# Sparse top-51 attention on one Trainium2 core: three counting rounds and one extra tile in place of four rounds

### What is the reference?

```python
B, S, HID = x.shape            # 8, 512, 128
H, D = 16, HID // 16           # 16 heads of 8
Q, K, V = heads(x @ Wq + bq), heads(x @ Wk + bk), heads(x @ Wv + bv)
scores = jnp.einsum('bhqd,bhkd->bhqk', Q, K) / np.sqrt(D)
k_keep = int(S * (1.0 - 0.9))  # 51
vals, idx = jax.lax.top_k(scores, k_keep)
sparse = jnp.zeros(...).at[rows, idx].set(vals)      # the others are 0, not -inf
attn = jax.nn.softmax(sparse, axis=-1)
out = jnp.einsum('bhqk,bhkd->bhqd', attn, V)
```

### Which lines change?

ROUNDS goes from 4 to 3, so 48 instead of 64 counts for each group. The level that GpSimd would have used in the fourth round is still computed, but only rows that missed are counted again, and only where a partition has exactly one missed row among its 16 tiles. `choose` (GpSimd) finds these rows and their new level; TensorE turns the selection, VectorE multiplies it into the queries, `join` (GpSimd) folds the four query blocks into one, TensorE makes one tile of scores from it, VectorE copies it, ScalarE counts it, and `close` (GpSimd) decides which rows are solved, which are flagged, and makes the work tile for a seventeenth MAX8. These parts stand at slots 13 to 15 of the step, and the flag sum of the next step waits for `close`. The counts are spread three to a slot, and those of a group begin at slot 12 of the step that makes its scores. All eight products for the upper work tiles now come ahead of `choose`.

```diff
-ROUNDS = 4
+ROUNDS = 3
+COUNTS = ROUNDS * TILES
+EARLY = 12
+PACE = COUNTS // SLOTS
...
             def _(pool):
+                pool.memset(score_k[:, :, :, :], 0.0).then_inc(s_zero, 1)
...
+                        wait(pool, s_cnt, COUNTS * group + COUNTS - TILES + j + 1)
+                        wait(pool, s_fin, (TILES + 1) * group + j - 7 if j >= 8 else (TILES + 1) * (group - 1) + 8 + j + 1)
...
+                    def fold(x, last):
+
+                        for w_ in (8, 4, 2):
                             wait_own()
+                            did(pool.tensor_tensor(several[:, 16 - 2 * w_:16 - w_], x[:, 0:w_], x[:, w_:2 * w_], ALU.add))
+                            x = several[:, 16 - 2 * w_:16 - w_]
+                        wait_own()
+                        did(pool.tensor_tensor(last[:, 0:1], x[:, 0:1], x[:, 1:2], ALU.add))
+
+                    def choose():
+
+                        wait(pool, s_cnt, COUNTS * g)
+                        wait(pool, s_sp, g - 2)
+                        wait_own()
+                        did(pool.tensor_scalar(err[:, :], cs[:, par, ROUNDS - 1, :], -0.5, S / 2 - AIM, ALU.mult, ALU.add))
+                        did(pool.tensor_scalar(count[:, par, 0:TILES], cs[:, par, ROUNDS - 1, :], -0.5, S / 2 + 0.25, ALU.mult, ALU.add))
+                        wait_own()
+                        did(pool.tensor_tensor(sq[:, :], err[:, :], err[:, :], ALU.mult))
+                        did(pool.tensor_tensor(move[:, :], err[:, :], sd[:, par, :], ALU.mult))
+                        wait_own()
+                        did(pool.tensor_scalar(wide[:, :], sq[:, :], 12.96, None, ALU.is_gt))
+                        fold(wide, single)
+                        wait_own()
+                        did(pool.tensor_scalar(single[:, :], single[:, :], 1.5, None, ALU.is_lt))
+                        wait_own()
+                        did(pool.tensor_tensor(sel[:, :], wide[:, :], single[:, 0:1].to_broadcast([P, TILES]), ALU.mult))
+                        wait_own()
+                        for h in range(2):
+                            did(pool.tensor_copy(sel_b[:, :, :, h, 0:ROWS],
+                                                 sel[:, :].rearrange("p (a h t) -> p a h t", a=2, h=2)[:, :, h, :].unsqueeze(3)
+                                                 .to_broadcast([P, 2, TB, ROWS])), s_sb)
...
+                    def join():
+
+                        wait(pool, s_qm, g)
+                        wait_own()
+                        did(pool.tensor_tensor(q_sel[0:HALF, :, 0:2, :], q_sel[0:HALF, :, 0:2, :], q_sel[0:HALF, :, 2:4, :], ALU.add))
+                        wait_own()
+                        did(pool.tensor_tensor(q_sel[0:HALF, :, 0, :], q_sel[0:HALF, :, 0, :], q_sel[0:HALF, :, 1, :], ALU.add), s_qf)
+
+                    def close():
+
+                        wait(pool, s_vc, g)
+                        wait_own()
+                        did(pool.tensor_scalar(err_v[:, :], cs_v[:, :], -0.5, S / 2 - AIM, ALU.mult, ALU.add))
...
+                        did(pool.tensor_tensor(fail[:, par, :], wide[:, :], plain[:, par, :], ALU.mult), s_cfin)
+                        wait(pool, s_fin, (TILES + 1) * (g - 1))
+                        pool.sem_inc(s_pass, 1)
+                        pool.tensor_tensor(score_v[:, :], side_v[:, :], score_v[:, :], ALU.mult).then_inc(s_vk, 1)
+
+                    if finals(g):
+                        for j in range(8, 12):
+                            under(j, 2)
                     if counts(g):
+                        update(g - 1, par, 0, 1)
...
+                        update(g - 1, par, 1, 1)
+                        for j in range(8):
+                            under(j, 1)
+                    if scores(g) and not (isinstance(g, int) and g == 0):
+
+                        wait_own()
+                        did(pool.tensor_copy(sd[:, new, :], m.sd[:, batch(0), r * TILES:(r + 1) * TILES]))
+                        wait_own()
+                        did(pool.tensor_scalar(nt[:, new, :], sd[:, new, :], -Z0, None, ALU.mult), s_nt)
+                    if counts(g):
+                        choose()
+                        join()
+                    if scores(g):
+                        update(g, new, 0, 0)
+                    if counts(g):
+                        close()
...
+                        if s == 13 and counts(g):
...
+                            wait(pe, s_sb, 2 * g)
+                            for pair in range(2):
+                                for t in range(TB):
+                                    mm = pe.matmul(cb[0:HALF, pair, t * P:(t + 1) * P],
+                                                   sel_b[:, pair, t, :, :].rearrange("p h c -> p (h c)")[:, 0:HALF], m.ident_b[:, :],
+                                                   start=True, stop=True)
+                            mm.then_inc(s_mu, 1)
+                        if s == 14 and counts(g):
+                            wait(pe, s_qf, g)
+                            for pair in range(2):
+                                mm = pe.matmul(cb[:, 0, :], q_sel[0:HALF, pair, 0, :], score_k[0:HALF, (r - 1) % 2, pair, :],
+                                               start=(pair == 0), stop=(pair == 1))
+                            mm.then_inc(s_vu, 1)
...
+                        if s < EARLY:
+                            if counts(g):
+                                for k in range(PACE):
+                                    tally(g - 1, (r - 1) % 2, PACE * (SLOTS - EARLY + s) + k)
+                        elif scores(g):
+                            for k in range(PACE):
+                                tally(g, r % 2, PACE * (s - EARLY) + k)
...
+                        if s == 15 and counts(g):
+                            wait(act, s_vcp, g)
+                            wait(act, s_nv, g)
+                            wait(act, s_vk, g - 1)
+                            act.activation(side_v[:, :], score_v[:, :], ACT.Sign, bias=level_v[:, 0:1], scale=-1.0,
+                                           accum_out=cs_v[:, 0:1]).then_inc(s_vc, 1)
...
+                        dve.max(ext[:, q, TILES, 1:9], score_v[:, :]).then_inc(s_fin, 1)
...
                     masks(g, 13)
+                    if counts(g):
+                        wait(dve, s_mu, g)
+                        dve.tensor_tensor(q_sel[0:HALF, :, :, :].rearrange("p a t n -> p a (t n)"), cb[0:HALF, :, :],
+                                          score_q[0:HALF, (r - 1) % 2, :, :], ALU.mult).then_inc(s_qm, 1)
                     if ends(g):
                         finish(g, r, batch)
                     masks(g, 14)
+                    if counts(g):
+                        wait(dve, s_vu, g)
+                        wait(dve, s_vk, g - 1)
+                        dve.tensor_copy(score_v[:, :], cb[:, 0, :]).then_inc(s_vcp, 1)
                     masks(g, 15)
```

More of the change, by code:

```diff
@@ L872, in search_attention @@
         move = sb("move", [P, TILES])
-        count = sb("count", [P, 2, TILES])
+        wide = sb("wide", [P, TILES])
+        gain = sb("gain", [P, TILES])
+        several = sb("several", [P, 16])
+        single = sb("single", [P, 1])
+        sel = sb("sel", [P, TILES])
+        sel_b = sb("sel_b", [P, 2, TB, 2, 64], BF16)
+        picked = sb("picked", [P, TILES])
+        nt_v = sb("nt_v", [P, 1])
+        level_v = sb("level_v", [P, 1])
+        cs_v = sb("cs_v", [P, 1])
+        err_v = sb("err_v", [P, 1])
+        sq_v = sb("sq_v", [P, 1])
+        ok_v = sb("ok_v", [P, 1])
+        solved = sb("solved", [P, 2, TILES])
+        plain = sb("plain", [P, 2, TILES])
+        q_sel = sb("q_sel", [P, 2, TB, P], BF16)
+        score_v = sb("score_v", [P, S])
+        side_v = sb("side_v", [P, S], BF16)
+        count = sb("count", [P, 2, TILES + 1])
         fail = sb("fail", [P, 2, TILES])
@@ L917, in search_attention @@
         LAG = 1
+        HALF = 64 + ROWS
+        OLD, NEW = 47, 6
         order = ["flag", "F0", "F1", "T"]
@@ L1023, in emit @@
                         sp.dma_start(vpq[:, p, :, :, :].rearrange("p t i c -> p (t i c)"), m.vp_store[batch(2), q]).then_inc(s_vld[p], 16)
+                    if not isinstance(g, int) or g + 1 < N:
+                        wait(sp, s_cu, TILES * g)
+                        wait(sp, s_vu, g)
+                        sp.sem_inc(s_pass3, 1)
+                        for_scores(batch(-1), (r + 1) % QUADS)
+                    if finals(g):
                         released(sp, g, "T")
@@ L1032, in _ @@
             def _(pool):
+                pool.memset(score_k[:, :, :, :], 0.0).then_inc(s_zero, 1)
                 pool.memset(one[:, :], 1.0).then_inc(s_init, 1)
+                pool.memset(sel_b[:, :, :, :, :], 0.0).then_inc(s_po, 1)
                 def emit(g, r, batch):
                     n = [0]
-                    base = 39 * (g - 1) + 1
-                    par = (r - 1) % 2
```

(141 more changed lines are left out.)

36 lines of the change are left out of this document (13 added, 23 removed).

### What did one profiled run look like?

One profiled execution on the slowest core, in us unless ns is written; L12 is line 12 of the kernel. 1 busy time (PEld: TensorE's weight loads), 2 busy tenths in 40 slices (PEclk: granted clock), 3 DMA queues, 4 the chain that ended last, 5 costly groups with the idle time before them and its releaser, 6 DMA issues. The chain is left out here.

```text
span 3797.9 us, 65581 instructions
## 1 busy us (share of the span) xinstructions
PE 2798.2 (74%) x16047; PEld 1144.3 (30%) x16047; DVE 2269.8 (60%) x4975; ACT 2442.0 (64%) x5574; POOL 945.4 (25%) x2074
## 2 busy tenths in 40 slices
PE   6888887997724677777667777776777746888877
PEld 4665655775400111111111111111111321222234
DVE  3554553333535667767777767767775435777755
ACT  2534433332349999999989999998996232656620
POOL 0000000001015544544544544544553010000000
PEclk8888888998755555555555555555555765999998
DMA  1000000000740100100101100101100053111100
GB/s 55 2 2 2 2 2 23 1 0 5 236 124 16 31 23 24 31 24 23 31 19 28 31 20 26 31 19 28 31 12 22 2 171 91 45 47 49 42 12 22
DMA packets 132818, 133.37 MB, mean 35 GB/s; under 512 B 16872, under 2 KB 115464, under 8 KB 132432
## 3 DMA queue, kind: packets, MB, share of 16 engines
q1 hardware_dynamic: 132432, 129.49, 11.9%
HBM read 73.73 MB, written 54.53 MB: 34 GB/s over the span
## 5 line engine op out<-in xcount | busy, mean ns | idle before, releaser
L1218 ACT ACTIVATE se_junk<-se_score,se_nt 128x512 bf16<-128x512 f32 x1536 | 1086.9, 716 | 52.6 <-DVE se_score L1253 37.7
L1056 POOL TENSOR_TENSOR se_work<-se_side,se_score 128x512 f32<-128x512 bf16 x512 | 585.8, 1169 | 250.9 <-DVE se_ext L1267 177.1
L1253 DVE TENSOR_SCALAR_CACHE_REDUCE se_score<-se_cb 128x512 f32<-128x512 f32 x512 | 347.4, 681 | 227.4 <-PE se_cb L1152 223.7
L1323 DVE TENSOR_SCALAR se_drop<-se_g_p 128x512 bf16<-128x512 f32 x512 | 351.6, 687 | 187.6 <-PE se_g_p L1171 181.8
L1180 PE MATMUL se_h_p<-se_drop,se_neg_i 128*128 128x512 bf16 x512 | 294.2, 575 | 225.7 <-ACT se_w L1230 225.6
L1171 PE MATMUL se_g_p<-se_stack_q,se_stack_k 54*128 54x512 bf16 x512 | 294.9, 576 | 209.0 <-DVE se_drop L1323 206.2
L1267 DVE MAX8 se_ext<-se_work 128x8 f32<-128x512 f32 x512 | 350.7, 686 | 123.2 <-issue 123.2
L1230 ACT ACTIVATE se_w<-se_h_p 128x512 f32<-128x512 f32 x512 | 303.0, 592 | 161.5 <-PE se_h_p L1181 159.5
L1633 DVE TENSOR_REDUCE dn_stat<-dn_s_p 128x1 f32<-128x512 f32 x512 | 324.0, 683 | 130.7 <-PE dn_s_p L1575 127.5
L1223 ACT ACTIVATE se_side<-se_score,se_level 128x512 bf16<-128x512 f32 x512 | 363.8, 727 | 0.0
L1613 ACT ACTIVATE dn_e<-dn_h_p 128x1024 f32<-128x1024 f32 x256 | 252.2, 1023 | 145.9 <-PE dn_h_p L1566 142.1
(11 more groups left out here) (307 smaller groups left out, 4524.0 us busy)
## 6 DMA issues: line engine op xcount, KB each, us to landing
parts<-ps_part SPq DMA_DIRECT2D x144, 128.0 KB, 2.3
se_stack_k<-parts SPq DMA_DIRECT2D x128, 96.0 KB, 2.6
parts<-pd_part SPq DMA_DIRECT2D x96, 128.0 KB, 2.4
v_store<-ps_v SPq DMA_DIRECT2D x8, 1024.0 KB, 4.5
se_vq<-v_store SPq DMA_DIRECT2D x32, 256.0 KB, 2.7
v_store<-pd_v SPq DMA_DIRECT2D x8, 1024.0 KB, 4.8
dn_vq<-v_store SPq DMA_DIRECT2D x32, 256.0 KB, 2.6
se_score_q<-parts SPq DMA_DIRECT2D x64, 96.0 KB, 2.3
```

Source lines behind the costliest of these rows:

```text
L1056: pool.tensor_tensor(work[:, j % 8, :], side[:, j, :], score[:, q, j, :], ALU.mult).then_inc(s_wk, 1)
L1218: act.activation(junk[:, n % 2, :], score[:, p, col, :], ACT.Sign, bias=nt[:, p, col:col + 1], accum_out=cs[:, p, rnd, col:col + 1]).then_ ...
L1253: dve.tensor_scalar(score[:, p, j, :], cb[:, j % 2, :], 1.0, LOW, ALU.mult, ALU.max, accum_out=rmax[:, p, j:j + 1]).then_inc(s_cf[j % 2], 1)
L1323: dve.tensor_scalar(drop[:, ch % 2, i, :], g_p[:, :], 0.0, None, ALU.is_lt).then_inc(s_mk, 1)
```

### How long did it take before?

| what | value |
|---|---|
| time, median of three runs | 3801.91 us (3798.95 to 3806.21) |
| time of the profiled execution | 3799.7 us |
| span of the profiled execution | 3797.9 us |
| busy over the span: PE / DVE / ACT / POOL | 74% / 60% / 64% / 25% |
| ScalarE busy in the sparse section (slices 12 to 30 of 40) | eight or nine tenths and more |
| granted TensorE clock there | five tenths of full speed |
| VectorE score copy L1253, mask L1323, MAX8 L1267, one of each | 681, 687, 686 ns |

### What was predicted before the run?

ScalarE bounds the search before; after, a ring through the new chain: 25 us plus 34 make 59 us, 1.6 more than now, about 50 us slower, plus a few for zeroing stacks. Likeliest 3855 us, range 3690 to 3960 us.

### Did it help?

Run time went up by 3.3%.

The changed kernel takes 3924.04 us (median of four runs, 3909.85 to 3939.71), the kernel before 3804.06 us beside it: a ratio of 1.0328 (95% interval 1.0305 to 1.0352), so 3.3% slower. The two profiled executions differ by 110 us (spans of 3908.1 and 3797.9 us). The flag operation of VectorE starts 32 times, so it marks 31 whole steps: they take 1865.6 us after and 1759.2 us before. Of the 110 us, 106 lie there and 4 outside. (The medians are 120 us apart: the profiled execution of the changed kernel is the fastest of its four.)

What follows compares the result with a forecast made beforehand.

Steps and rivals of the forecast that it cites:

- tile section: Stretch of a step from its first MAX8 to its last; forecast at 34 us.
- ScalarE would have time to spare: ScalarE, busy 53.4 us a step, loses 16 counts (11.5 us), gains one, and is left with about 43 us.
- a ring through the chain: Dependency loop through the extra tile's chain into the next step's first MAX8, forecast to hold the step at 59 us.
- the growth of the ring: Forecast ring of 59 us, 1.6 us more than the present step, hence about 50 us slower.
- the chain and branch: From a step's last MAX8 to the next step's first, including 3.8 us idle at the branch; forecast at 25 us.
- the present step: Step of the kernel before, taken as 57.4 us from 334 products, 20.9 steps of 16.
- the sum: Added estimates: 25 us from last MAX8 to next first, plus 34 from first to last, a ring of 59 us.
- The turn, the product, `join` and the extra score tile: Chain term for TensorE's turn, VectorE's product, `join` and the extra score tile, put at 6 us together.
- 31 us of its own: VectorE's 16 MAX8, 16 copies and 12 masks between first and last MAX8, at 0.69 us each.
- an update that GpSimd reaches late: Update that GpSimd reaches only after the fourth MAX8; one reason for taking 34 us from first MAX8 to last.

### Why the forecast of a slowdown was right and its size was not

The main cause: the chain of the extra tile (choice of rows on GpSimd, turn, score tile, count, close) begins only behind the last MAX8 of a step, and the next step's flag sum, branch and first MAX8 wait for its end. With it the kernel takes 3924 us; with three rounds and no extra tile, and no row flagged, 3606 us, at the same tile section of 31.8 us. From the last MAX8 to the next first it is 27.3 us with the chain, 19.3 us without, and 21.8 us in the kernel before.

- **That ScalarE would have time to spare, and that this would not shorten the step, was right.** ScalarE's busy time fell from 1116 to 871 us in 1200 us, but its wait for the exponential's input rose from 71 to 258 us in the same stretch.
- **That a ring through the chain would set the step was right.** Moving only the extra count ahead of one exponential started it 1.9 us earlier and made each step 1.7 us and the kernel 64 us shorter, with the same work on every engine.
- **The step that failed is the growth of the ring: 1.6 us a step was forecast, and the profiles show 2.7.** In the new ring the chain and branch were put at 25 us and take 27.3; the tile section was put at 34 us and takes 31.85. That their sum of 59 us was met (59.1) was luck: the two errors nearly cancelled. But the present step was taken as 57.4 us, an average that held two slow steps with flagged tiles; without these it is 56.7 us at the median, so the difference was too small. In means over all steps without a flagged tile, from flag to flag, it is 58.9 us against 56.2; these 2.7 us over 31 steps are 83 of the 106 us by which the steps grew, where about 50 were forecast.
- **Why the chain is longer than the sum.** The turn, the product, `join` and the extra score tile were put at 6 us and take 7.4, because `join` stands behind the rest of `choose` on GpSimd: from the end of VectorE's product to the end of `join` 3.9 us pass, though its two operations take 1.15 and 0.67 us.
- **Why the tile section is shorter.** The forecast gave VectorE 31 us of its own there, at 0.69 us for each of 44 operations, and let ScalarE stall for an update that GpSimd reaches late. In the trace these rows last 0.69 us but follow each other every 0.60 us, so VectorE is busy for 27.0 of the 31.85 us, and the wait for that update is 5.9 us in 20 steps. The section lost 3.1 us, from 34.94 us before; VectorE's waits for TensorE's score products fell by 3.0 us a step, and TensorE's own waits for ScalarE's exponentials from 149 to 95 us in 1200. That the relief of ScalarE did this fits these waits, but no run isolated it.
- **Left out of the sum: the fallback.** The forecast gave it nothing. Three rounds and one spare tile flag four tiles where four rounds flagged two. The excess of the steps with flagged tiles over the mean of the others rose from 16 to 39 us, so they give the other 23 of the 106 us. The two new ones lie in one group. With each recounted row taken as solved they stayed and the other two vanished; so the new ones come from partitions in which more than one row missed, which the spare tile cannot serve. With no tile flagged the kernel took 3883 us.
- **One reading of the experiments failed too.** With the flag sum freed from the extra tile's result the kernel took 3869 us, where 3770 to 3810 was expected: TensorE then waited for the loads of the next scores, 48 us in 1200, and these wait for the extra score tile, whose operands they overwrite. The flag sum still began 1.6 us earlier, but the next step's first MAX8 only 0.7 us: the last VectorE operation before the branch, which takes 0.18 us in the changed kernel, took 0.81 us in the mean beside GpSimd's product for the extra tile. No run took either away, so how much each holds is open.
- **Also open:** every fourth step is about 1.6 us longer than its neighbours in the changed kernel. It is the tile section that is longer there (33.4 to 33.7 us), by an idle time of VectorE of 1.6 to 1.9 us ahead of an early score copy for which the profile names no releaser; no run went after it.

### What carries over to other kernels?

Work taken from the fullest engine pays only as far as the next ring of dependencies allows: add up, for one step, the time from the last result that a chain needs to the first instruction that waits for its end, and compare it with the step before counting busy time. A small decision made at the end of a step and branched on at the start of the next is dear: here some twenty GpSimd operations on at most 17 columns, one extra 512-column tile with what selects its rows, and ten hand-overs between engines cost more time than dropping 16 full counts from an engine that was 93% busy had saved. And subtract like from like: take the present step from undisturbed steps, marker to marker, and not from an average that holds rare slow paths.

### What did the runs show of the hardware?

Four VectorE operations on 128x32 elements, in a row and behind the last MAX8, took 1.1 us each in the kernel before in the step shown here, while GpSimd ran its products of 1.17 us:

```profile
2318.76 4.53 POOL L1056 TENSOR_TENSOR se_work<-se_side,se_score 128x512 f32<-128x512 bf16 x4 [0.32 <-ACT se_side L1223]
2318.90 1.08 DVE L1388 CAST se_stat_part<-se_stat 128x32 bf16<-128x32 f32 x1
2320.01 1.08 DVE L1390 TENSOR_TENSOR se_stat_rest<-se_stat,se_stat_part 128x32 f32<-128x32 f32 x1
2321.13 1.09 DVE L1392 CAST se_stat_part<-se_stat_rest 128x32 bf16<-128x32 f32 x1
2322.26 1.11 DVE L1394 TENSOR_TENSOR se_stat_part<-se_stat_rest,se_stat_part 128x32 bf16<-128x32 f32 x1
```

In the changed kernel, where GpSimd runs operations of 0.2 to 0.3 us at that time, the groups of 1500 to 2700 us show the same two middle ones at a fifth of it:

```profile
L1531 DVE CAST se_stat_part<-se_stat_rest 128x32 bf16<-128x32 f32 x21 | 4.1, 197 | 0.7
L1529 DVE TENSOR_TENSOR se_stat_rest<-se_stat,se_stat_part 128x32 f32<-128x32 f32 x21 | 4.1, 195 | 0.7
```

Each of the four had kept the pace of one GpSimd product. The Trainium skill, page "SBUF — State Buffer", section "Who interferes with whom", says that the two engines share one pair of SBUF ports under an exclusive lock, which a VectorE instruction needs in a two-port mode or with two inputs in SBUF, and that the later one waits for the other's whole instruction; the trace agrees, with 1.08 us beside products of 1.17 us and 0.20 us beside small operations. The run whose flag sum did not wait for the extra tile shows it on one operation that no edit touched: VectorE's sum of two 128x16 tiles ahead of the branch took 0.18 us in the changed kernel, and 1.15 us where a GpSimd product of 1.17 us had begun 0.05 us before it. In the means of 1500 to 2700 us the four operations take 3.8 us a step before and 0.8 after, so by these rows the new order gave back up to 3 us a step behind the last MAX8, where the chain took more.

The branch itself costs by the way it goes. In the changed kernel VectorE stands idle ahead of the first MAX8 for 1.1 us in the three steps with a flagged tile, which take the first of the two paths in the program, and for 3.8 us at the median in the others, which take the second. Two such steps of the changed kernel, one of each kind:

```profile
1994.89 0.69 DVE L1399 MAX8 se_ext<-se_work 128x8 f32<-128x512 f32 x1 [1.08 <-issue]
...
2064.32 0.70 DVE L1399 MAX8 se_ext<-se_work 128x8 f32<-128x512 f32 x1 [3.78 <-issue]
```

The kernel before shows the same, 1.1 us in its two steps with a flagged tile and 4.0 us at the median in the others. This time lies in the ring, so by these rows the path that nearly every step takes costs it about 2.7 us more than the other one (an estimate); no run exchanged the two paths, so why the second one starts later stays open.
